# A gated cross-attention and expert layer on one core: attention's end reordered, a block's downward products behind the next block's upward ones, and tokens by ScalarE

## The edit

TensorE's order: the second half of the attention of tiles 6 and 7 moves ahead of `turn_x2(5)`, `places(0)` ahead of `attend(7, 0)`, and later turnings and gate logits move by a step; `places(1)` moves behind the first block's upward products. In the blocks, `turn_hidden(i-1)` now lies inside `up_block(i)`, after its first three matmuls, and `down_block(i-1)` follows `up_block(i)`. ScalarE and VectorE split and write in the same new order. `tokens_of`, which copies a block's column of the token table for the gather, moves from VectorE to ScalarE and takes in `column_of`. On VectorE `choose(0)` moves ahead of `split_p(7, 0)`, `list_first`, `settle(1)` and `spots(1, ...)` move back, and `weigh(0)` moves forward. GpSimd splits expert weights one step sooner or later around `normal_p`.

```diff
 # TensorE
-            def up_block(i, e):
+            def up_block(i, e, between):
...
+                        if mat + k == 0:
+                            between()
...
             attend_and_turn(5)
+            attend(6, 0)
             turn_x2(4)
-            attend_and_turn(6)
+            turn_p(7, 0)
+            attend(6, 1)
+            turn_p(7, 1)
+            places(0)
+            attend(7, 0)
+            gate_logits(4)
+            attend(7, 1)
             turn_x2(5)
-            attend(7, 0)
-            gate_logits(5)
-            places(0)
+
             pe.wait_ge(wf_lo, JS)
             pe.wait_ge(x1_ok, NT - 2)
             shared_up(0)
-            attend(7, 1)
-            turn_x2(6)
+            gate_logits(5)
             pe.wait_ge(x1_ok, NT - 1)
             shared_up(1)
+            turn_x2(6)
             shared_turn(0)
+            shared_up(2)
             gate_logits(6)
-            shared_up(2)
             shared_turn(1)
-            turn_x2(7)
             pe.wait_ge(settled, 1)
             shared_down(0)
             shared_up(3)
-            gate_logits(7)
+            turn_x2(7)
             shared_turn(2)
             shared_down(1)
+            gate_logits(7)
...
-            places(1)
             e = [expert_of(0)]
+            turn_block(0)
             shared_turn(7)
-            turn_block(0)
             shared_down(6)
...
-                up_block(i, e[i])
+                up_block(i, e[i], lambda: turn_hidden(i - 1) if i > 0 else None)
                 if i == 0:
                     shared_down(7)
+                    places(1)
...
-                if 0 < i < NBLK - 1:
-                    turn_hidden(i - 1)
-                if 1 < i < NBLK - 1:
-                    down_block(i - 2, e[i - 2])
                 if i == 1:
                     weight_table(0)
+                if i > 0:
+                    down_block(i - 1, e[i - 1])
                 if i == 2:
                     token_table(1)
                 if i == 5:
                     weight_table(1)
-                if i == NBLK - 2:
-                    down_block(NBLK - 3, e[NBLK - 3])
-                    turn_hidden(NBLK - 2)
-            down_block(NBLK - 2, e[NBLK - 2])
             turn_hidden(NBLK - 1)
             down_block(NBLK - 1, e[NBLK - 1])
 # ScalarE
-            def column_of(i):
+            def tokens_of(i):
                 if i in (0, FIRST):
                     act.wait_ge(list_ok, 1 if i == 0 else 2)
-                return act.value_load(col[0:1, i:i + 1], min_val=0, max_val=(NE * NJ if i < FIRST else NCOL) - 1)
+                    act.wait_ge(tokt_ok, 1 if i == 0 else 2)
+                c = act.value_load(col[0:1, i:i + 1], min_val=0, max_val=(NE * NJ if i < FIRST else NCOL) - 1)
+                act.copy(tok[:, i:i + 1], tok_tab[:, bass.ds(c, 1)]).then_inc(tok_ok, 1)
+                return c
...
+            normal_x2(4)
             split_p(6, 1)
+            split_w(12)
+
+            split_p(7, 0)
             split_x2(4)
-            split_w(14)
-            normal_x2(5)
-            split_p(7, 0)
-            split_w(15)
-
+            split_w(13)
             split_p(7, 1)
...
             for i in range(NBLK):
                 if i + 1 < NBLK:
                     split_block(i + 1)
+                if i > 0:
+                    split_hidden(i - 1)
                 silu_block(i)
                 if i == 0:
                     shared_out(NT - 1)
-                if 0 < i < NBLK - 1:
-                    split_hidden(i - 1)
-                if 1 < i < NBLK - 1:
-                    out_block(i - 2, c[i - 2])
...
+                if i > 0:
+                    out_block(i - 1, c[i - 1])
+                if i == 2:
+                    c.append(tokens_of(FIRST))
+                if i > 1 and i + FIRST - 1 < NBLK:
+                    c.append(tokens_of(i + FIRST - 1))
 # VectorE
+            add_attention(5)
             split_p(6, 1)
+            choose(0)
+            split_p(7, 0)
             split_x2(4)
-            add_attention(5)
             statistics(5)
             aggregate(5)
-            split_p(7, 0)
-            choose(0)
-            read_logits(4)
-
             split_p(7, 1)
             add_attention(6)
             statistics(6)
             aggregate(6)
-            split_x2(5)
             settle(0)
-            shared_gate(0)
-            read_logits(5)
+            read_logits(4)
...
             for i in range(NBLK):
                 if i + 1 < NBLK:
                     split_block(i + 1)
+                if i > 0:
+                    split_hidden(i - 1)
                 gate_block(i)
                 if i == 0:
-                    weigh(0)
+                    settle(1)
+                    spots(1, 4, 6)
                     spots(1, 6, 8)
-                if 0 < i < NBLK - 1:
-                    split_hidden(i - 1)
-                if i == NBLK - 2:
-                    split_hidden(NBLK - 2)
                 if i == 1:
+                    read_weights(0)
                     select(1)
                     list_rest()
                 if i == 2:
-                    read_weights(0)
                     read_tokens(1)
-                    tokens_of(FIRST)
-                    tokens_of(FIRST + 1)
-                if i == 3:
+                if i == 4:
                     weigh(1)
```

More of the change, by code:

```diff
@@ L855, in _ @@
             split_p(2, 0)
-            for n in range(2, 6):
+            for n in range(2, 5):
                 split_p(n, 1)
@@ L864, in _ @@
                 split_p(n + 1, 0)
+            split_p(5, 1)
+            split_x2(3)
+            exponent(7)
+            split_p(6, 0)
+            normal_x2(4)
             split_p(6, 1)
+            split_w(12)
+            split_p(7, 0)
             split_x2(4)
-            split_w(14)
-            normal_x2(5)
-            split_p(7, 0)
-            split_w(15)
+            split_w(13)
             split_p(7, 1)
@@ L877, in _ @@
             act.activation(warm[:, :], mhalf[:, 0:1], ACT.Silu)
+            normal_x2(5)
             split_x2(5)
+            split_w(14)
+            shared_silu(0)
             normal_x2(6)
-            shared_silu(0)
-            split_w(16)
[L883 to L887, removed]
+            split_w(15)
+            shared_silu(1)
+            split_x2(6)
+            shared_split(0)
+            normal_x2(7)
+            shared_silu(2)
+            shared_split(1)
+            split_w(16)
+            shared_out(0)
+            shared_silu(3)
             split_x2(7)
-            shared_split(1)
+            shared_split(2)
             split_w(17)
-            for n in range(3, NT):
+            c = []
+            for n in range(4, NT):
                 shared_out(n - 3)
@@ L894, in _ @@
                 shared_split(n - 1)
+                if n > 4:
+                    for i in range(2 * n - 10, min(2 * n - 8, FIRST)):
+                        c.append(tokens_of(i))
             shared_out(NT - 3)
+            split_block(0)
             shared_split(NT - 1)
-            split_block(0)
             shared_out(NT - 2)
-            c = [column_of(0)]
             for i in range(NBLK):
@@ L906, in _ @@
                     shared_out(NT - 1)
-                if 0 < i < NBLK - 1:
-                    split_hidden(i - 1)
-                if 1 < i < NBLK - 1:
-                    out_block(i - 2, c[i - 2])
-                if i + 1 < NBLK:
-                    c.append(column_of(i + 1))
-                if i == NBLK - 2:
-                    out_block(NBLK - 3, c[NBLK - 3])
-                    split_hidden(NBLK - 2)
-            out_block(NBLK - 2, c[NBLK - 2])
+                if i > 0:
[4 more added lines that the diff above has]
+                    c.append(tokens_of(i + FIRST - 1))
             split_hidden(NBLK - 1)
@@ L1072, in choose @@
                 dve.tensor_scalar(keep[:, t0:t1, :], rank[:, t0:t1, :], 2.0, tg[:, 1:2], ALU.is_lt, ALU.mult).then_inc(wpart, 1)
-                dve.wait_ge(wpart, h * 3 + 1)
+                dve.wait_ge(wpart, h * 8 + 1)
                 dve.tensor_tensor(rest[:, t0:t1, :], rest[:, t0:t1, :], from_end[:, t0:t1].unsqueeze(2).to_broadcast([P, nt, NE]),
@@ L1081, in settle @@
                 dve.wait_ge(place_done, h + 1)
-                dve.wait_ge(wpart, h * 3 + 3)
+                dve.wait_ge(wpart, h * 8 + 3)
                 dve.tensor_tensor(place[:, a:z].rearrange("p (t e) -> p t e", e=NE), place_ps[h][:, t0:t1, :], rest[:, t0:t1, :],
@@ L1108, in weigh @@
                 a, z = t0 * NE, t1 * NE
-                n, k = z - a, 6 + h * 5
+                n, k = z - a, h * 8 + 3
                 dve.wait_ge(lexp_ok, h + 1)
@@ L1187, in read_weights @@
                                   tab_ps[:, :, 2:5, :].rearrange("p e v j -> p e j v"), AX.X, ALU.add).then_inc(wgt_ok, 1)
-            def tokens_of(i):
-                c = dve.value_load(col[0:1, i:i + 1], min_val=0, max_val=NCOL - 1)
```

(50 more changed lines are left out.)

## The computation

```python
# x: 4 x 256 tokens of 256; ctx: 4 x 64 of 128; 16 heads of 128 on 8 key/value heads
x = x + tanh(g_xattn) * attention(layernorm(x), ctx, Wq, Wk, Wv, Wo)   # softmax over 64 keys
h = layernorm(x).reshape(1024, 256)
probs = softmax(h @ gate_w.T)                        # 4 experts
combine = top_2_weights(probs)                       # 2 of 4 kept, not renormalized
y = shared_swiglu(h, sw1, sw3, sw2)                  # hidden 256
for e in range(4):                                   # hidden 512
    y = y + combine[:, e:e+1] * ((silu(h @ w1[e].T) * (h @ w3[e].T)) @ w2[e].T)
out = x + tanh(g_ffn) * y
```

## The kernel as it stood

| | |
|---|---|
| median of 3 runs | 256.19 us |
| profiled execution, its own time | 257.69 us |
| its span in the trace | 256.0 us |
| mean granted TensorE clock | 0.971 |
| busy: TensorE, VectorE, ScalarE, GpSimd | 221.4, 154.2, 119.7, 130.3 us |

### Profiler output for the unedited kernel

One profiled execution on the slowest core, in us unless ns is written; L12 is line 12 of the kernel. 1 busy time (PEld: TensorE's weight loads), 2 busy tenths in 40 slices (PEclk: granted clock), 3 DMA queues, 4 the chain that ended last, 5 costly groups with the idle time before them and its releaser, 6 DMA issues.

```text
span 256.0 us, 4802 instructions
## 1 busy us (share of the span) xinstructions
PE 221.4 (86%) x1490; PEld 190.7 (74%) x1490; DVE 154.2 (60%) x352; ACT 119.7 (47%) x225; POOL 130.3 (51%) x121
## 2 busy tenths in 40 slices
PE   3899899989999997657799679999999999998720
PEld 1777677768999996656688568788988988987620
DVE  1389879999887887476956777543433433432300
ACT  3377578737565667443334324343444444442300
POOL 4125222452779998944267660556546645623322
PEclk9999999999999999979799999999999999999985
DMA  6825438021117443420012220322332342331231
GB/s 206 262 102 178 133 108 277 8 70 53 49 24 216 141 104 128 143 65 20 20 44 83 82 64 1 61 44 46 52 68 45 52 73 42 52 53 22 23 41 22
DMA packets 12775, 20.99 MB, mean 82 GB/s; under 512 B 2032, under 2 KB 7664, under 8 KB 12752
## 3 DMA queue, kind: packets, MB, share of 16 engines
q1 hardware_dynamic: 9104, 15.71, 20.0%
q0 software_dynamic: 3648, 4.98, 12.0%
HBM read 16.10 MB, written 4.59 MB: 81 GB/s over the span
## 4 chain that ended last, share of the span: by engine, by line
PE 52%; DMA 22%; DVE 8%; issue 7%; ACT 4%; POOL 3%; POOLq 1%; SPq 1%; DVEq 0%; ACTq 0%
DMA out_dram<-probs,tok 17%; PE bankR L358 5%; PE bankQ L242 4%; PE bankP L242 4%; PE bankQ L244 4%; PE bankQ L243 4%; PE bankP L244 4%; PE bankP L243 4%; DMA raw<-kvq_dram 4%; PE bankS L242 4%; PE bankS L244 4%; PE bankS L243 4%; ACT probs L808 2%; PE bankP L335 2%; PE bankR L405 2%
## 5 line engine op out<-in xcount | busy, mean ns | idle before, releaser
L1443 POOL DMA_INDIRECT out_dram<-probs,tok x19 | 30.1, 1586 | 49.9 <-ACT probs L808 36.1
L1415 POOL TENSOR_TENSOR reg<-raw,reg 128x768 fp32r<-128x768 f32 x16 | 29.4, 1841 | 5.0 <-ACT reg L765 5.0
L242 PE MATMUL bankS<-reg,hT 128*128 x76 | 22.9, 301 | 2.4 <-DVE hT L1204 1.5
L1434 POOL DMA_INDIRECT probs<-x2d,tok x19 | 20.3, 1066 | 6.5 <-issue 4.7
L1383 POOL TENSOR_TENSOR w_lo<-raw,w_hi 128x512 fp32r<-128x512 f32 x8 | 10.4, 1298 | 25.6 <-ACT w_hi L689 25.6
L244 PE MATMUL bankS<-reg,hT 128*128 x76 | 21.4, 281 | 0.0
L243 PE MATMUL bankS<-reg,hT 128*128 x76 | 21.4, 281 | 0.0
L795 ACT CAST hT<-bankR 128x512 fp32r<-128x512 f32 x19 | 11.1, 586 | 20.5 <-PE bankR L552 20.5
L1396 POOL TENSOR_TENSOR probs<-probs,rcp 128x1024 f32<-128x1024 f32 x8 | 15.3, 1908 | 9.6 <-DVE rcp L993 9.6
L1204 DVE TENSOR_TENSOR hT<-bankR,hT 128x512 fp32r<-128x512 f32 x19 | 13.1, 692 | 10.3 <-ACT hT L795 10.2
L242 PE MATMUL bankP<-reg,gT_hi 128*128 x40 | 16.5, 413 | 0.0
(11 more groups left out here) (232 smaller groups left out, 711.6 us busy)
## 6 DMA issues: line engine op xcount, KB each, us to landing
raw<-ffn_dram SPq DMA_DIRECT2D x18, 384.0 KB, 3.1
raw<-kvq_dram SPq DMA_DIRECT2D x7, 384.0 KB, 3.6
probs<-wo_dram SPq DMA_DIRECT2D x8, 256.0 KB, 2.7
x_sb<-x_dram SPq DMA_DIRECT2D x1, 1024.0 KB, 6.3
x2d<-xn SPq DMA_DIRECT2D x8, 128.0 KB, 1.7
out_dram<-x_sb SPq DMA_DIRECT2D x8, 128.0 KB, 1.7
probs<-x2d,tok POOLq DMA_INDIRECT x19, 2.9
out_dram<-probs,tok POOLq DMA_INDIRECT x19, 3.8
```

What stands on the lines that cost most here:

```text
L242: eng.matmul(acc, l_hi, r_hi, start=start, stop=False, **kw)
L1415: pool.tensor_tensor(lo, raw[:, (m + 2) % RS, :], hi.bitcast(F32), ALU.subtract).then_inc(wf_lo, 1)
L1434: pool.indirect_dma_start(out=x_blk[:, i % 4, :], out_offset=None, in_=x2d[:, :], in_offset=bass.IndirectOffsetOnAxis(ap=tok[:, i:i + 1], ...
L1443: pool.indirect_dma_start(out=out[:, :], out_offset=bass.IndirectOffsetOnAxis(ap=tok[:, i:i + 1], axis=0), in_=y_blk[:, i % 4, :], in_offs ...
```

## Measured

The kernel now needs 3.6% less time.

The kernel after takes 247.39 us (median of 10 runs, 245.91 to 248.19), the one before 256.7 us in the same measurement (10 runs, 255.44 to 260.72). The ratio is 0.9642, with a 95% interval of 0.9611 to 0.9673: 9.3 us less by the medians. In some runs the core's granted clock is lower and the time some per cent longer (259.56 and 260.72 us of the ten before); the ratios leave such slow runs out, and without them the medians are 9.0 us apart.

The account below looks back on a forecast made before the run. TensorE was taken to bound the kernel where the expert blocks run. The sum was 256.2 - 4.5 - 4.3 + 1.0 = 248.4, taken as 248.0 us because ScalarE's output no longer delays a late downward product; range 243.5 to 253.5.

Parts of the forecast that it names:

- Attention's end: Ahead of the expert blocks: of TensorE's waits of 4.9 and 2.9 us, 4.5 of 7.8 us won, the rest returning on VectorE.
- a help to the first gather: Ahead of the blocks: tokens taken off VectorE help the first gather; no size of its own given.
- ScalarE's wait as the reason why the choice starts late: Attention's end: VectorE stood 3.3 us for ScalarE's late probability split; the new ScalarE order removes it, so the choice starts sooner.
- Steady blocks keep their time: Expert blocks, 180 to 225 us: TensorE busy without a break, its matmuls unchanged, one block staying at about 4.8 us.
- The start of the blocks could cost 1 us: First expert blocks: the early downward product and the second token table could cost 1 us.
- no wait for outputs late in the blocks: Late blocks: ScalarE's output no longer holds up a downward product, so the forecast was taken as 248.0 instead of 248.4.
- 4.3 us off the end, by scatters that start a block sooner: Kernel's end: downward products one block earlier put the last three scatters at about 236.5, 241.5 and 246.2, saving 4.3 us.
- The strongest way to the other side: Blocks: hidden rows turned too soon, TensorE waiting 0.6 us in each of 19, giving about 259 us; chance of slower 0.06.

## Looking back

### Why the total was right and two of its terms were wrong

The main cause of the 9.3 us is ahead of the expert blocks: from the turning of the first tile's probabilities to the second block's turning the kernel takes 81.6 us where it took 89.2, because VectorE's serial work on routing stands less in front of what TensorE waits for. TensorE's waits there fell from 11.9 to 5.4 us. Two parts of that were shown alone. With only the choice of experts moved one line up on VectorE, in the kernel before, the ratio was 0.9846 (0.9802 to 0.9891) and the medians of the runs that the ratio takes in went from 256.90 to 252.96 us. With only the token copies put back on VectorE, the kernel after took 250.13 us against 247.39 (ratio to before 0.9732 against 0.9642). By the traces each is worth 3.4 us of that stretch; with the 1.2 us by which the old order of blocks lengthened the blocks, they make 8.0 of the 8.5 us that the marks in the traces show. They were measured from different ends, so the sum is a check and no proof, and the other moves of the new order (places, turnings, list, weights) were not tried singly.

- **Attention's end, forecast as 4.5 us won of 7.8 us of waits.** Right in kind, too small: the stretch ahead of the blocks gave 7.6 us. The mis-sized term is this one. Two things were left out of it. The copies of tokens on VectorE were named as a help to the first gather only, and cost 3.4 us on TensorE's path: with them back, TensorE stood 2.76 us for a split of the shared expert. And the clock: of two dips to 1.2 GHz, 3.4 us long each, that the kernel before had behind its waits of 4.9 and 2.9 us, one fell away, worth up to 1.7 us of matmul time. It is part of the 3.4 us of either run above, as one dip went with the choice ahead and one came back with the token copies. About 0.8 us more is the wait of the second `places`, TensorE's part in sorting the last four tiles' tokens, which moved behind the first block's upward products and stands for nothing there.
- **ScalarE's wait as the reason why the choice starts late.** The wait of 3.3 us was there, but taking it away alone, by moving ScalarE's split of the probabilities one line up in the kernel before, won nothing (256.61 us, ratio 0.9995, 0.9955 to 1.0036). The choice began 2.5 us sooner, ran while GpSimd split expert weights, and two of its operations of 0.2 us took 1.41 and 1.77 us. In the kernel after the choice meets two such splits as well: it lasts 4.9 us (99.41 to 104.29) instead of 3.3, and is now TensorE's largest wait there, 1.7 us. What the choice gives comes from its place in the order: with it one line up it began 4.0 us sooner, and in the kernel after 6.4 us, counted from the first tile's turning.
- **Steady blocks keep their time.** Right: outputs follow each other by 4.82 us before and by 4.85 us after.
- **The start of the blocks could cost 1 us, and no wait for outputs late in the blocks.** The cost did not come, and the wait of 0.9 us went: the blocks took 1.0 us less. With the old order of blocks alone put back in the kernel after they took 1.2 us more and the kernel 248.81 us against 247.39.
- **4.3 us off the end, by scatters that start a block sooner.** This step failed: it came out as nothing. The forecast put the third last scatter's lateness down to two downward products close together, and took for granted that the scatters ahead of it would keep up with their outputs. The bunching did go, but in the kernel after the sixteenth scatter already issues 3.7 us behind the end of its output (225.15 - 221.45), where it had been 1.1 us (235.91 - 234.79); the three after it follow at 4.7 to 5.0 us and end as late as before. What holds the scatters is GpSimd's own order, which the change left as it was while the outputs came a block sooner. GpSimd issues in order, and gathers that wait for their tokens now stand ahead of outputs that are ready. There are two such holds. The second scatter stands behind the gathers of the sixth and seventh block and issues 5.0 us late; in the steady blocks a scatter stands behind the gather of a later block, whose token ScalarE copies only behind that scatter's own output, and is 2.5 us late or more. Taking away one was not enough. With the second scatter moved ahead of the two gathers the kernel took 247.96 us and the last scatter was as late as before; with the tokens copied by VectorE the sixteenth was 4.0 us late. With both taken away (that scatter ahead, and ScalarE's copies ahead of the output), the last scatter issued 2.2 us behind the last output's start and not 5.2: 2.9 of the 4.3 us by the traces. The kernel took 245.64 us against 247.28 on the same chip (246.80 for the runs that the ratio takes in), ratios 0.9575 and 0.9668 with intervals that touch. With the blocks' old order put back the sixteenth was again 1.1 us behind its output, with the tokens still by ScalarE.
- **The strongest way to the other side**, hidden rows turned too soon and 0.6 us lost in each block, did not happen: TensorE shows no wait for them in the blocks.

So 248.0 us met 247.39 by luck in the sum: a term too small by 3.1 us, and blocks that took 1.0 us less where they were to cost up to 1.0 us more, stood against a term of 4.3 us that was nothing.

### What to carry to other kernels

When an engine's instruction order is fixed, price the serial chains of tiny operations and register loads by the time they hold the engine, not by their busy time: five copies of 0.15 us on VectorE made the stretch ahead of the blocks 3.4 us longer here, and 2.2 us of that are VectorE's idle time in front of three of them. Before counting on a series of transfers moving up with its inputs, walk the issuing engine's order for one period and ask what stands ahead of each issue and when that is released. And when a wait is taken away, look at what the other engines run in the time into which the work moves.

### What the runs showed of the hardware

Small operations of VectorE stand for a subtraction of GpSimd that runs at the time. In the kernel after, VectorE's timeline has these in the choice of experts:

```profile
99.48 0.21 DVE L1070 TENSOR_TENSOR gt<-logits 128x64 f32<-128x64 f32 x1
99.61 1.88 DVE L1072 TENSOR_TENSOR eq<-logits 128x64 f32<-128x64 f32 x1
...
102.30 1.70 DVE L1085 TENSOR_SCALAR keep<-rank 128x16 bf16<-128x16 f32 x1
```

and GpSimd's timeline these:

```profile
99.57 1.84 POOL L1414 TENSOR_TENSOR reg<-raw,reg 128x768 fp32r<-128x768 f32 x1
102.17 1.80 POOL L1414 TENSOR_TENSOR reg<-raw,reg 128x768 fp32r<-128x768 f32 x1 [0.75 <-ACT reg L766]
```

Two like operations, 0.13 us apart, take 0.21 and 1.88 us, the first begun ahead of GpSimd's and the second behind its start; the long ones end within 0.1 us of GpSimd's (99.61 + 1.88 = 101.49 and 99.57 + 1.84 = 101.41; 104.00 and 103.97). With GpSimd's splits moved behind the choice, in the kernel before with the split ahead, each of its operations took 0.26 us or less and the choice 1.7 us instead of 4.5, while the two operations that the splits then met took 1.47 and 1.87 us. Not every operation is held: in the kernel with only the split ahead a TENSOR_REDUCE began at 105.83, inside GpSimd's subtraction from 105.63, and took 0.22 us.
The Trainium skill, "SBUF — State Buffer", section "Who interferes with whom", says that VectorE and GpSimd share a pair of ports under an exclusive lock, and that the one which comes second "**fully blocks** (not throttle)". By that rule, which names VectorE's operations with two inputs in SBUF and its fast copies and `tensor_scalar`, the traces agree: the held operations are of these kinds.

The granted clock fell behind waits. In the kernel before it was 0.83 in 110 to 120 us, behind TensorE's 4.9 us wait, and 0.83 again in 120 to 130, behind the one of 2.9; taken by single microseconds it was 0.50 from 112 to 114 us and from 125 to 128, and 1.00 from 115 to 118. In the kernel with only ScalarE's split moved it was 0.66, 0.83 and, in 140 to 150 us, 0.83, and the 1.2 us that the shorter wait had won did not show in the time.
The Trainium skill, "TensorE: Matmul & The Clock Gate", section "What's actually happening", describes a gate that passes half of the clock's pulses after idle time; the traces agree in the two levels.

An indirect DMA that adds a block of 128 rows to the output lands a median of 3.8 us after its issue in the kernel before and 3.9 in the kernel after, and a chain of them, each waiting for the one before, runs at 4.5 to 5.5 us a piece, with single ones of up to 6.1. Against blocks of 4.85 us it makes up no lost time: with the tokens by VectorE the seventh scatter was 2.4 us behind its output and the fourteenth 4.0.
